# Splitting the row weighing of an eight-head graph pass between VectorE and ScalarE

**Profiler page.** How to read it: one execution, slowest core, us unless ns; L and a number is a source line. 1 busy time by engine, 2 the same in 40 slices (tenths; PEclk the granted TensorE clock), 3 DMA queues, 4 the chain that set the end, 5 groups by cost and what they waited for, 6 DMA issues and landing times. The chain is left out here.

```text
span 9553.1 us, 104386 instructions
## 1 busy us (share of the span) xinstructions
PE 5614.4 (59%) x22765; PEld 4321.9 (45%) x22765; DVE 5320.3 (56%) x14840; ACT 3080.2 (32%) x9163; POOL 5007.7 (52%) x5076
## 2 busy tenths in 40 slices
PE   1332663582565477766666634786878854555496
PEld 0332442472343354444444433675666643323485
DVE  8664667583787521122212344457888857777332
ACT  1001882011000133323233246334777712332121
POOL 0775772465773027757757557204666526776201
PEclk9998776685776676677777755798888875555698
DMA  1221662452552025545545411006777634554254
GB/s 58 52 50 42 159 160 59 126 163 75 154 158 84 17 72 157 153 141 157 151 143 157 138 14 13 20 26 181 212 212 211 199 111 122 136 134 123 97 184 146
DMA packets 754712, 1138.54 MB, mean 119 GB/s; under 512 B 179239, under 2 KB 569050, under 8 KB 753850
## 3 DMA queue, kind: packets, MB, share of 16 engines
q0 software_dynamic: 245568, 612.79, 24.5%
q1 hardware_dynamic: 508666, 520.67, 17.1%
HBM read 798.04 MB, written 334.92 MB: 119 GB/s over the span
## 5 line engine op out<-in xcount | busy, mean ns | idle before, releaser
L635 POOL DMA_INDIRECT G<-l_mixed,src_main x1326 | 1255.9, 947 | 776.3 <-POOLq L68 373.1
L658 PE MATMUL psum<-weighed,ident 128*128 128x256 f32 x2652 | 1108.4, 561 | 529.4 <-ACT weighed L647 527.0
L771 PE MATMUL psum<-weighed,ident 128*128 128x260 f32 (+2 forms) x2380 | 850.9, 516 | 770.3 <-DVE state L836 347.8
L986 PE MATMUL psum_s<-weighed,ident 128*128 128x258 f32 (+1 forms) x2652 | 1006.6, 534 | 439.3 <-ACT weighed L938 437.1
L658 PEld LDWEIGHTS psum<-weighed,ident 128*128 128x128 f32 x2652 | 649.4, 269 | 978.1 <-ACT weighed L647 888.2
L771 PEld LDWEIGHTS psum<-weighed,ident 128*128 128x128 f32 x2380 | 606.3, 289 | 1014.5 <-issue 393.8
L680 DVE SCALAR_TENSOR_TENSOR state<-state,cont_main,psum 128x256 f32<-128x256 f32 x660 | 317.2, 481 | 1315.8 <-PE psum L658 1315.8
L903 POOL DMA_INDIRECT G<-l_left,src_main x884 | 851.1, 963 | 269.4 <-issue 269.4
L739 POOL DMA_INDIRECT G<-l_source,src_main x884 | 840.1, 950 | 280.9 <-issue 241.6
L986 PEld LDWEIGHTS psum_s<-weighed,ident 128*128 128x128 f32 x2652 | 647.0, 261 | 699.3 <-ACT weighed L938 595.5
L647 ACT ACTIVATE weighed<-G,weight_main 128x256 f32<-128x256 f32 x1326 | 601.0, 500 | 1092.0 <-DMA G<-l_mixed,src_main 1092.0
(11 more groups left out here) (435 smaller groups left out, 11612.5 us busy)
## 6 DMA issues: line engine op xcount, KB each, us to landing
run<-state SPq DMA_DIRECT2D x663, 128.0 KB, 1.9
run<-state SPq DMA_DIRECT2D x442, 129.0 KB, 3.4
w1s<-in_L_ffn_w SPq DMA_DIRECT2D x32, 1024.0 KB, 7.8
w2s<-in_L_ffn_w SPq DMA_DIRECT2D x32, 1024.0 KB
run<-state SPq DMA_DIRECT2D x221, 132.0 KB
run<-state SPq DMA_DIRECT2D x221, 130.0 KB
run<-state SPq DMA_DIRECT2D x221, 128.5 KB, 2.2
rows_i<-in_dst_rows SPq DMA_DIRECT2D x56, 448.0 KB, 4.6
```

Source lines behind the costliest of these rows:

```text
L635: pool.indirect_dma_start(out=G[:, r % RING, k, :], out_offset=None, in_=e.source, in_offset=bass.IndirectOffsetOnAxis(ap=g.src[:, r * K + ...
L658: last = pe.matmul(psum[:, r % WR, 0:F], C.ident[:], weighed[:, r % WR, k, :], start=(k == 0), stop=(k == K - 1))
L771: last = pe.matmul(psum[:, r % PB, 0:W], C.ident[:], weighed[:, r % WR, k, :], start=(k == 0), stop=(k == K - 1))
L986: last = pe.matmul(psum_s[:, r % 2, part, 0:w], C.ident[:], weighed[:, r % WR, k, part * w:(part + 1) * w], start=(k == 0), stop=(k == K - 1))
```

**Old kernel.**

| what | value |
|---|---|
| median of 3 runs | 9564.35 us (9564.02 to 9568.44) |
| profiled execution, own time | 9554.85 us |
| its span | 9553.1 us |
| busy share of the span | PE 59%, DVE 56%, POOL 52%, ACT 32% |
| granted TensorE clock, mean | 0.74 |
| the second layer's pass, 2412 to 2985 us: busy | DVE 481.01, POOL 404.56, PE 343.30, ACT 28.85 us |
| the first layer's pass, 944 to 1500 us: busy | DVE 369.11, POOL 408.36, PE 349.48, ACT 453.18 us |

**Computes.**

```python
s_u = x @ W_u.T + b_u                       # 8 heads
s_v = x @ W_v.T
e = s_u[src] + s_v[dst]
e = jnp.where(e >= 0, e, 0.2 * e)
m = jax.ops.segment_max(e, dst, num_segments=n_nodes)
e_exp = jnp.exp(e - m[dst])
denom = jax.ops.segment_sum(e_exp, dst, num_segments=n_nodes)
probs = e_exp / denom[dst]
xh = x.reshape(n_nodes, head_dim, num_heads)   # the head is the inner index
msg = xh[src] * probs[:, None, :]
out = jax.ops.segment_sum(msg, dst, num_segments=n_nodes)
```

**Patch.** In the pass with eight interleaved heads VectorE multiplies only slot 0 of each row. Slot 1 is multiplied by ScalarE in eight operations per row, one per head, each over 32 elements with a stride of eight elements in input and output; the scale is the exponential that ScalarE wrote beside the features. TensorE and the gathers wait for a second semaphore, `last_slot_made`, as well. ScalarE's drain after the exponentials now runs for both kinds of pass.

```diff
@@ pool: before gathering into a ring row
                         pool.wait_ge(weighed_made, r - RING + 1)
+                        if not by_head:
+                            pool.wait_ge(last_slot_made, r - RING + 1)
@@ scalar: after the two exponentials
-                    if by_head:
-                        act.drain()
+                    act.drain()
+                    if not by_head:
+                        for r in range(s, s + n):
+                            for h in range(H):
+                                last = act.activation(weighed[:, r % WR, K - 1, h:F:H], G[:, r % RING, K - 1, h:F:H],
+                                                      ACT.Copy, scale=weighed[:, r % WR, K - 1, F + h:F + h + 1])
+                            last.then_inc(last_slot_made, 1)
+                    else:
                         for r in range(s, s + n):
                             for k in range(K):
                                 for h in range(H):
@@ tensor: before the matmuls of a row
                     pe.wait_ge(weighed_made, r + 1)
+                    if not by_head:
+                        pe.wait_ge(last_slot_made, r + 1)
@@ vector: weigh
-                        v.tensor_tensor(e.per_head(weighed[:, r % WR, :, 0:F]), e.per_head(G[:, r % RING, :, 0:F]),
-                                        e.spread(power[:, c % 3, r - s, 0:K]), ALU.mult).then_inc(weighed_made, 1)
+                        v.tensor_tensor(e.per_head(weighed[:, r % WR, 0:K - 1, 0:F]),
+                                        e.per_head(G[:, r % RING, 0:K - 1, 0:F]),
+                                        e.spread(power[:, c % 3, r - s, 0:K - 1]), ALU.mult).then_inc(weighed_made, 1)
```

More of the change, by code:

```diff
@@ L726, in sum_rows @@
         gathered, stored = ph.sem_ring("gathered", RING), ph.sem_ring("stored", SR)
-        scored, powered, weighed_made, summed, state_made = (ph.sem(n) for n in (
-            "scored", "powered", "weighed_made", "summed", "state_made"))
+        scored, powered, weighed_made, last_slot_made, summed, state_made = (ph.sem(n) for n in (
+            "scored", "powered", "weighed_made", "last_slot_made", "summed", "state_made"))
         with nc.Block() as block:
```

**Effect.** New time over old: 0.9971, so close to no change.

| what | before | changed |
|---|---|---|
| median of 8 runs each | 9560.79 us | 9531.99 us |
| lowest and highest | 9551.35 to 9568.44 us | 9528.69 to 9537.09 us |
| span of the profiled execution | 9553.1 us | 9535.3 us |
| second layer's pass, start of the first weighing to start of the copy of the last state | 575.1 us | 551.3 us |

The ratio of the changed kernel to the one before is 0.9971, with a 95% interval of 0.996 to 0.9981: a gain of 28.8 us by the medians, and of 18 to 38 us by the interval. The pass itself, where the change acts, became 23.8 us shorter between the two profiled executions. The other 5.0 us of the medians' difference lie within the scatter of the runs, which is 17 us wide for the kernel before; the two profiled spans differ by 17.8 us, less than the pass gained.

A forecast was written before the change was run, and what follows sets the result against it. VectorE was taken to pace the pass before, GpSimd's gathers at 7.5 us per chunk after; 20 us from 74 chunks plus a few microseconds at the end made about 24 us, so 9540 us, range 9531 to 9557 us.

The forecast's parts named there:

- VectorE sets the pace, but only just: Second layer's pass before: VectorE takes 7.78 us per chunk of three rows, GpSimd's six gathers 7.5 us.
- Worth only what lies above GpSimd's 7.5 us: Same pass: VectorE falls to some 7.0 us per chunk, but only 0.27 us per chunk counts.
- The sum: Whole gain in the second layer's pass: faster chunks plus a shorter end, about 24 us.
- The pace: Chunks of the second layer's pass: 0.27 us saved in each of 74, 20 us.
- The end of the pass: After the last gathers, near 2947 us, two VectorE chunk turns follow; end near 2963 us, a few microseconds gained.
- ScalarE was forecast to need about 6.3 us per chunk: Changed pass: 24 scalings at 0.245 us, 5.9 us, plus two exponentials; under 7.5 us, so nothing waits on them.
- The way to a slower kernel: Stride of eight makes a scaling about 0.35 us, ScalarE 8.9 us per chunk, kernel about 9645 us; chance of slower 0.09.

**Why the prediction was right.**

The forecast was a gain of about 24 us, to 9540 us; the kernel took 9532.0 us, inside the forecast range of 9531 to 9557 us, and 28.8 us less than before (18 to 38 us). The second layer's pass, the only part that the change touches, became 23.8 us shorter, as forecast. That the kernel came out 8 us below the forecast time, 1 us above the lower end of the range, has another cause: the forecast started from the median of the three runs before that were known, 9564.35 us, and the median of all eight is 3.6 us lower; and the medians differ by 5.0 us more than the pass gained. Neither belongs to the mechanism; both are within the scatter of the runs (9551 to 9568 us before).

The main cause is this: before, VectorE's chain of score, weighing and carrying paced the pass at 7.82 us per chunk of three rows. Halving its weighing brought that chain to about 7.0 us (6.98 us between two chunks, 7.08 us in the mean, in a run where gathers do not hold it). But six gathers by GpSimd take 7.5 us, and so the pass stopped at 7.51 us. The pair of runs that shows it left one gather in six out: in the kernel before that changed the pass by 0.1 us (575.1 to 575.0 us), in the changed kernel it took 31.4 us off (551.3 to 519.9 us). With one gather in six left out of both, the change is worth 55.1 us of the pass, nearly all of the 59 us that it takes from VectorE's weighing (1.88 to 1.07 us in each of 73 full chunks).

- "VectorE sets the pace, but only just": right. Without a sixth of the gathers the pass before stayed as long, and GpSimd's waits for the weighing rose from 26.2 to 117.4 us.
- "Worth only what lies above GpSimd's 7.5 us": right. VectorE gave up about 0.8 us per chunk, of which 0.31 us shortened the pass. Most of the rest is idle time of VectorE ahead of each chunk's first score operation, where it now waits for gathered rows: this rose from 20.1 to 54.6 us. With VectorE's weighing cut further, from 256 to 8 elements, the pass took 550.5 us instead of 551.3 us.
- The sum was right in its total, and its two terms were shifted. The pace was forecast to give 20 us and gave 22.5 us, because the forecast took the distance of one pair of chunks, 7.78 us, and the mean over the pass was 7.82 us: in 12 of the 72 chunks before VectorE's chain is longer, for the most part by a further gap, such as one of 0.43 us ahead of a score operation. The end of the pass, forecast at "a few microseconds", gave 1.3 us. The end itself was forecast near 2963 us and came at 2962.5 us.
- ScalarE was forecast to need about 6.3 us per chunk and to finish before VectorE reaches the same chunk: right. It needed 6.4 us, and in the chunk looked at it ended 0.9 us ahead. With one scaling per row instead of eight, which takes about 334 us of work from ScalarE, the pass took 552.0 us, no less.
- The way to a slower kernel, scalings of 0.35 us through the stride, did not occur: 24 took 5.89 us, 0.245 us each. That this is exactly the price forecast is in part luck, as no scaling with a stride had been timed; 64 adjacent elements at 0.245 us each stood in for 32 strided ones. The room was small: at about 0.29 us each (an estimate from 7.5 us and the 0.48 us that the exponentials took), 24 scalings and the exponentials would have filled the 7.5 us of the gathers.

What made this forecast possible was a second pass of the same code in the trace. The first layer's pass has the same gathers and already did all its weighing on ScalarE, with 24 scalings per chunk of 64 elements at 0.245 us. It showed the state after the change (VectorE waiting for a gather) and gave a price for the new operations that was taken from a like form and not from the form itself.

**What to carry to other kernels.**

Before work is moved from the engine that sets the pace, add up the next engine's time for the same unit of work, with the gaps between its instructions: the gain ends there, here at 7.5 us of gathers, of a saving that would have gone to 7.0 us. An engine that is idle for want of input (ScalarE here, 28.85 us busy in 573 us) can take work even in a form that is dear per element, as long as its sum stays under the new pace and its results come before the next consumer needs them. To find out which engine paces a loop, shorten one suspect in the kernels before and after the change and see which of the two moves.

**What the runs showed of the hardware.**

A scaling on ScalarE over 32 elements with a stride of eight took about as long as one over 64 adjacent elements: 339 ns against 333 ns in the mean, and 0.245 us each in an unbroken run of either (5.89 us for 24, 3.92 us for 16). The kernel before has two adjacent forms, in the first layer's pass (944 to 1500 us) and in that of the routing graph (5590 to 6000 us):

```profile
L760 ACT ACTIVATE weighed<-G,weighed 128x64 f32<-128x64 f32 x1762 | 428.4, 333 | 5.9
L760 ACT ACTIVATE weighed<-G,weighed 128x4 f32<-128x4 f32 x1224 | 235.5, 282 | 4.2
```

So 60 adjacent elements cost 51 ns, 0.85 ns each; by that line 32 adjacent ones would take about 306 ns (an estimate), and the stride costs some 33 ns, as if each element counted about twice. No run here timed 32 adjacent elements, so the price of the stride is an estimate and not a measurement.

The Trainium skill, "ScalarE: Activation LUTs", section "What ACT_TABLE_LOAD costs", gives 280 ns and 0.833 ns per element for an operation with one operand that holds a value for each partition, as the scale does here, and says that back-to-back operations overlap by about 93 ns. The trace agrees for adjacent elements (333 ns for 64, 498 ns for 256), and not for the strided ones, for which an estimate by that page would be 307 ns against 339 ns measured. The Trainium skill, "SBUF — State Buffer", section "Door 1: The DMA port swizzle", says that each access which crosses to a new 16-byte line pays a penalty; a stride of eight 4-byte elements is such a case. The 339 ns are in keeping with that, but no run here shows that the lines are the reason.

An indirect gather of 128 rows kept its price in every kernel here, 948 to 953 ns and a gap of 0.30 us, whether ScalarE was busy for 6.4 us of a chunk or for about 2, and whether VectorE's weighing took 680, 412 or 154 ns.
